# Self-attention projections moved between the head blocks, and the first two experts' rows gathered by a one-hot matrix product

## The diff under test

It has these parts.

- **Projections.** The order of the 12 projections becomes v0, v1, v2, q0, k0, v3, then q and k of block 1, 2, 3, all in banks 6 and 7 in turn. Only the first six come ahead of the blocks. q and k of block 1 follow the first scores; those of blocks 2 and 3 stand between `block_scores(u + 1)` and `block_values(u)` for u = 0 and 1. Within a block the transposes now come ahead of the next block's scores. On ScalarE the copies of these projections follow the exponentials, and the reciprocals of u-1 stand between the second and the third weights copy of u. As `TT` is still read, the attention's result goes to a tile of its own, `AO`.
- **Normalisation and gate.** VectorE normalises each block right after its statistics. The gates of three blocks go to bank 2 with a sigmoid of their own, the fourth to bank 3 with a second sigmoid.
- **The first experts' rows.** VectorE builds, from the slots, a matrix `OHF` for each token block with 176 columns (`FIRST`, the slots of experts 0 and 1 and 16 more). Four times four matmuls of `XL` with `OHF` give the first 176 columns of `XET` directly; ScalarE copies them from banks 0 and 1. pair_up(0) waits for these copies only. Chunk 0 is no longer loaded or transposed, chunk 1 gives only its columns from 176 on, and the one-hot transposes and chunks 1 and 2 come behind pair_up(0). The scatter is as before; SyncE also waits for the product before it loads chunks, as `XG` lies over `XL`.

```diff
+FIRST = 2 * CAP + TAIL
+XCH = [1] + [min((2 * CAP * (m + 1) + TAIL - 1) // P + 1, NXC) for m in range(1, NPAIR)] + [NXC]
+GRP = [3 + 3 * m + XCH[m] - XCH[0] for m in range(NPAIR + 1)]
+PROJ = [("v", 0), ("v", 1), ("v", 2), ("q", 0), ("k", 0), ("v", 3)] + [(a, u) for u in range(1, 4) for a in "qk"]
+PROJ_BANK = [6, 7, 6, 7, 6, 7, 6, 7, 6, 7, 6, 7]
-    put("slot", np.arange(CAP)[None, :])
+    put("slot", np.arange(FIRST)[None, :])
...
             eng.wait_ge(S_["st_x"], 16 * 2 * B)
+            eng.wait_ge(S_["first_ps"], 2)
             for h in range(NXC // 2):
-                load(XG[:, 2 * h:2 * h + 2, :], xgv[:, 2 * h:2 * h + 2, :], f"ld_xg{h}")
+                lo = max(2 * h, 1)
+                load(XG[:, lo:2 * h + 2, :], xgv[:, lo:2 * h + 2, :], f"ld_xg{h}")
...
+            for n in range(3):
+                projected(n)
+            columns(3, 5, "ta_ps", "ta_sb")
+            for n in range(3, 6):
+                projected(n)
+            eng.preload_act_table_set("natural_log_exp_and_others")
+            exponents(0)
+            projected(6)
+            projected(7)
+            for u in range(4):
+                weights(u, (0, 1))
+                if u:
+                    row_reciprocals(u - 1)
+                weights(u, (2, 3))
+                if u + 1 < 4:
+                    exponents(u + 1)
+                if u + 2 < 4:
+                    projected(8 + 2 * u)
+                    projected(9 + 2 * u)
...
-            eng.activation(PR[:, :, :], PS[:, 2, 0:B * E].rearrange("p (a b) -> p a b", b=E),
-                           ACT.Sigmoid).then_inc(S_["probs"], 1)
+            eng.activation(PR[:, 0:3, :], PS[:, 2, 0:3 * E].rearrange("p (a b) -> p a b", b=E), ACT.Sigmoid)\
+               .then_inc(S_["probs"], 1)
+            eng.wait_ge(S_["lg_ps"], 2)
+            eng.activation(PR[:, 3, :], PS[:, 3, 0:E], ACT.Sigmoid).then_inc(S_["probs"], 1)
+            for j in range(2):
+                eng.wait_ge(S_["first_ps"], j + 1)
+                eng.activation(XET[:, 2 * j:2 * j + 2, 0:FIRST], PS[:, j, 0:2 * FIRST]
+                               .rearrange("p (a b) -> p a b", b=FIRST), ACT.Copy).then_inc(S_["first_sb"], 1)
...
-                tt(TT[:, u, :], PS[:, 6, :], ARC, mul).then_inc(S_["ao_sb"], 1)
+                tt(AO[:, u, :], PS[:, 6, :], ARC, mul).then_inc(S_["ao_sb"], 1)
...
-                if b:
-                    normal(X, b - 1, 15 + b, done="xl")
-            normal(X, 3, 19, done="xl")
+                normal(X, b, 16 + b, done="xl")
...
             eng.tensor_copy(SCU[:, :, :], SC2[:, :, :]).then_inc(S_["slots"], 1)
+            eng.wait_ge(S_["av_ps"], 4)
+            for b in range(B):
+                link(ts(OHF[:, b, :], c("slot"), SC2[:, b, 0:1], None, ALU.is_equal))
+                eng.scalar_tensor_tensor(out=OHF[:, b, :], in0=c("slot"), scalar=SC2[:, b, 1:2], in1=OHF[:, b, :],
+                                         op0=ALU.is_equal, op1=add).then_inc(S_["ohf"], 1)
...
             def project(n):
+                a, u = PROJ[n]
+                if n >= 2:
+                    eng.wait_ge(S_["qkv_sb"], n - 1)
...
             def block_scores(u):
+                eng.wait_ge(S_["qkv_sb"], 5 if u == 0 else 6 + 2 * u)
...
             def block_values(u):
                 if u:
                     eng.wait_ge(S_["ao_sb"], u)
+                eng.wait_ge(S_["qkv_sb"], min(10 + 2 * u, 12))
...
             block_scores(0)
+            project(6)
+            project(7)
             for u in range(4):
+                block_transposes(u)
                 if u + 1 < 4:
                     block_scores(u + 1)
-                block_transposes(u)
+                if u + 2 < 4:
+                    if u:
+                        eng.wait_ge(S_["ao_sb"], u)
+                    project(8 + 2 * u)
+                    project(9 + 2 * u)
                 block_values(u)
...
+            eng.wait_ge(S_["tm_sb"], 1)
+            columns(2, 0, 2 * B, "tm_ps")
+            for b in range(B - 1):
+                last = gate(b)
+            last.then_inc(S_["lg_ps"], 1)
+            columns(3, 1, 2 * B, "tm_ps")
             gate(3).then_inc(S_["lg_ps"], 1)
...
-            for n in range(2):
-                row_columns(n, n)
+            eng.wait_ge(S_["ohf"], B)
+            for j in range(2):
+                for x in range(2):
+                    k = 2 * j + x
+                    for b in range(B):
+                        last = mm(PS[:, j, x * FIRST:(x + 1) * FIRST], XL[:, b, k * P:(k + 1) * P], OHF[:, b, :],
+                                  start=b == 0, stop=b == B - 1)
+                last.then_inc(S_["first_ps"], 1)
+            pair_up(0)
             eng.wait_ge(S_["ohl"], 1)
             for n, src in enumerate((OHM, OHT[0], OHT[1])):
...
-            pair_up(0)
```

More of the change, by code:

```diff
@@ L787, in row_reciprocals, with weights @@
                 eng.activation(ARC, ARC, ACT.Exp, scale=-1.0).then_inc(S_["a_rec"], 1)
-            for u in range(4):
-                for j in range(4):
-                    n = 4 * u + j
-                    eng.wait_ge(S_["a_shift"], n + 1)
-                    eng.activation(PB[:, j, :], PB[:, j, :], ACT.Exp, scale=SCALE).then_inc(S_["a_exp"], 1)
-                if u:
-                    row_reciprocals(u - 1)
-                for j in range(4):
-                    n = 4 * u + j
-                    eng.wait_ge(S_["pt_ps"], n + 1)
+            def weights(u, part):
+                for j in part:
+                    eng.wait_ge(S_["pt_ps"], 4 * u + j + 1)
                     if u and j == 0:
@@ L1448, in _ @@
             eng.wait_ge(S_["ta_sb"], B)
+            for n in range(3, 6):
+                project(n)
             eng.wait_ge(S_["f2_sb"], B)
-            for n in range(3, 12):
-                project(n)
-            eng.wait_ge(S_["qkv_sb"], 12)
             def block_scores(u):
+                eng.wait_ge(S_["qkv_sb"], 5 if u == 0 else 6 + 2 * u)
                 for j in range(4):
@@ L1513, in _ @@
                 for k in range(KD):
-                    last = mm(PS[:, 4 + b, :], TT[:, k, b * T:(b + 1) * T], WTR[:, 3, k, :], start=k == 0, stop=k == KD - 1)
+                    last = mm(PS[:, 4 + b, :], AO[:, k, b * T:(b + 1) * T], WTR[:, 3, k, :], start=k == 0, stop=k == KD - 1)
                 last.then_inc(S_["o_ps"], 1)
@@ L1517, in _ @@
                     columns(b - 2, b % 2, 2 * B, "tm_ps")
-            for b in range(2, B):
-                eng.wait_ge(S_["tm_sb"], b - 1)
-                columns(b, b % 2, 2 * B, "tm_ps")
-                gate(b - 2)
-            gate(2)
+            eng.wait_ge(S_["tm_sb"], 1)
[4 more added lines that the diff above has]
+            columns(3, 1, 2 * B, "tm_ps")
             gate(3).then_inc(S_["lg_ps"], 1)
@@ L1577, in pair_down @@
                 last.then_inc(S_["m2_ps"], 1)
-            for n in range(2):
-                row_columns(n, n)
+            eng.wait_ge(S_["ohf"], B)
[7 more added lines that the diff above has]
+            pair_up(0)
             eng.wait_ge(S_["ohl"], 1)
             for n, src in enumerate((OHM, OHT[0], OHT[1])):
-                eng.wait_ge(S_["tg_sb"], n + 1)
+                if n == 2:
+                    eng.wait_ge(S_["tg_sb"], 1)
                 for b in range(B):
```

51 lines of the change are left out of this document (25 added, 26 removed).

## The program it belongs to

```python
x = x + xattn(layernorm(x), ctx, ...)     # cross-attention with top-32 scores, a state-space filter, a feed-forward net
x = x + attn(layernorm(x), Wq, Wk, Wv, Wo)
x = x + ffn(layernorm(x), gate_w, w1, w2)
```

## The kernel as it stood

| | |
|---|---|
| median of 3 runs | 830.06 us (829.92 to 830.92) |
| the profiled execution | 831.57 us, of which the span of instructions 829.7 us |
| TensorE matmul busy | 681.4 us, 82% of the span |
| VectorE, ScalarE, GpSimd busy | 384.3, 271.4, 232.9 us |
| mean granted TensorE clock | 0.884 of full speed |
| moved by DMA | 133.15 MB |

### One profiled run, no edit

One profiled execution on the slowest core, in us unless ns is written; L12 is line 12 of the kernel. 1 busy time (PEld: TensorE's weight loads), 2 busy tenths in 40 slices (PEclk: granted clock), 3 DMA queues, 4 the chain that ended last, 5 costly groups with the idle time before them and its releaser, 6 DMA issues.

```text
span 829.7 us, 10035 instructions
## 1 busy us (share of the span) xinstructions
PE 681.4 (82%) x3820; PEld 316.6 (38%) x3820; DVE 384.3 (46%) x1176; ACT 271.4 (33%) x577; POOL 232.9 (28%) x146
## 2 busy tenths in 40 slices
PE   4969549838468699999999999787619999999996
PEld 2323225314244354444444444353413333333333
DVE  5988778978995616560003520271562100111104
ACT  1857689379678110013110011272200110110010
POOL 2488876747758910000000100000130000000012
PEclk9967668858568799999999999897759999999999
DMA  9870322403609350014032050004654899999924
GB/s 299 265 260 22 103 74 76 178 1 94 249 0 316 75 239 17 1 40 163 0 126 78 0 203 0 1 1 187 219 205 161 310 373 353 374 370 391 370 83 140
DMA packets 63649, 133.15 MB, mean 160 GB/s; under 512 B 8368, under 2 KB 18544, under 8 KB 63088
## 3 DMA queue, kind: packets, MB, share of 16 engines
q1 hardware_dynamic: 59200, 123.13, 41.1%
q0 software_dynamic: 1920, 6.29, 2.6%
q10 hardware_dynamic: 2480, 3.08, 1.2%
HBM read 122.07 MB, written 8.32 MB: 157 GB/s over the span
## 4 chain that ended last, share of the span: by engine, by line
PE 65%; ACT 11%; DVE 11%; DMA 6%; issue 3%; POOL 2%; SPq 1%; DVEq 0%; ACTq 0%; POOLq 0%
PE PS L1551 7%; PE PS L1401 7%; PE PS L1421 7%; PE PS L1569 7%; PE PS L1323 6%; PE PS L1177 4%; DMA AR<-in_ctxT 4%; PE PS L1210 4%; PE PS L1575 4%; PE PS L1438 3%; PE PS L1556 3%; PE PS L1253 3%; DVE AR L927 2%; PE PS L1227 2%; PE PS L1514 2%
## 5 line engine op out<-in xcount | busy, mean ns | idle before, releaser
L411 POOL TENSOR_TENSOR RS<-VE,CST 128x1 f32<-128x1 f32 (+1 forms) x18 | 11.2, 620 | 291.0 <-DVE VE L849 288.7
L1227 PE MATMUL PS<-AR,QT 32*128 32x512 f32 x128 | 44.2, 766 | 40.3 <-ACT AR L593 39.7
L1210 PE MATMUL PS<-AR,WK 128*128 128x512 f32 x96 | 58.7, 771 | 20.2 <-DMA AR<-in_ctxT 20.2
L1146 DVE COPY AR<-PS 128x512 f32<-128x512 f32 x10 | 6.8, 690 | 138.5 <-PE PS L1177 138.5
L886 DVE MAX8 KA<-AR 128x8 f32<-128x64 f32 x512 | 66.4, 209 | 2.3 <-issue 1.0
L560 POOL DMA_INDIRECT AR<-expert_rows,SLU x8 | 8.2, 1031 | 195.0 <-DMA expert_rows<-TT 192.9
L1401 PE MATMUL PS<-TT,AR 128*128 128x512 f32 (+2 forms) x144 | 55.5, 546 | 3.3 <-ACT TT L760 3.3
L1569 PE MATMUL PS<-AR,TT 128*32 128x512 f32 x512 | 56.4, 592 | 0.8 <-issue 0.8
L1551 PE MATMUL PS<-AR 128*32 128x512 f32 x512 | 56.7, 595 | 0.0
L1323 PE MATMUL PS<-AR 128*128 128x512 f32 x128 | 55.9, 593 | 0.9 <-ACT AR L738 0.8
L1421 PE MATMUL PS<-AR 128*128 128x512 f32 x128 | 55.5, 593 | 0.9 <-ACT AR L769 0.9
(11 more groups left out here) (286 smaller groups left out, 1190.1 us busy)
## 6 DMA issues: line engine op xcount, KB each, us to landing
AR<-in_w SPq DMA_DIRECT2D x32, 2048.0 KB, 12.0
AR<-in_ctxT SPq DMA_DIRECT2D x16, 768.0 KB, 7.9
AR<-in_ctx SPq DMA_DIRECT2D x16, 768.0 KB, 6.9
AR<-in_W SPq DMA_DIRECT2D x2, 4096.0 KB, 12.8
token_rows<-AR SPq DMA_DIRECT2D x1, 2560.0 KB, 10.7
AR<-token_rows SPq DMA_DIRECT2D x5, 512.0 KB, 6.4
X<-in_x SPq DMA_DIRECT2D x2, 1024.0 KB, 5.4
AR<-AR POOLq DMA_DIRECT2D x8, 256.0 KB, 4.0
```

What stands on the lines that cost most here:

```text
L1210: last = mm(PS[:, 4 + n % 2, :], WK[:, j, :], CXT[slot][:, j, :], start=j == 0, stop=j == KV - 1)
L1227: mm(PS[:, 2 * (k % 2) + j, :], QT[r, t], KT[b % 2][r, cols], start=True, stop=False)
```

## Forecast, written ahead of the run

TensorE was taken to lead the chain of waits, its holes in the attention blocks and routing. Terms -6.8 - 2.0 - 8.2 + 0.2 = -16.8 us gave a median of 813.3 us; forecast 809.5 to 817.5 (70%), range 808 to 819.

## Timing with the edit

Faster: a run takes 1.4% less time than it did.

The changed kernel takes **818.82 us** (816.78 to 819.07), the kernel before 830.13 in the same comparison: 11.3 us less; the ratio estimated from all runs is 0.9857 [0.9839, 0.9874]. The forecast was 813.3, 16.8 us less. The profiled execution takes 818.58 us with a span of 816.8 (before: 831.57 and 829.7). The spans differ by 12.9, and it is this 12.9 that can be followed through the trace. The first scores and the output projection come where the prediction put them (507.57 for 506.9, 564.72 for 564.85), and the best experts 2.3 us earlier than it had them (585.29 for 594.35 less the 6.8 of part A). Two items don't: the end of part C and the end of the kernel.

A forecast was written before the change was run, and what follows sets the result against it.

The forecast's parts named there:

- part A: Attention blocks: six projections moved between the blocks bring the output projection forward, -6.8 us (-5 to -9).
- part C: Routing to second expert pair: the first two experts' rows made by a one-hot product, -8.2 us (-5 to -11).
- rival 2: Attention blocks: ScalarE's projection copies hold values(u), 2 to 3 us more per cycle; 819 us, chance 9%.
- The cycle: Attention blocks: one round of transposes, next scores, two projections, the wait for their copy, and values; 14.4 us.
- Rival 1: Attention blocks: TensorE's clock falls to half in two cycles, costing 25 us; 838 us, chance 4%.
- Part B: Gates and normalisation ahead of the best experts: split gates and prompt normalisation start MAX8 earlier, -2.0 us (0 to -2.2).
- and 0.3 of handover: Between product and first expert matmul: 0.3 us of handover, beside 0.46 for the second copy to SBUF.
- the prediction's own sign: Routing: the first expert matmul comes 11 to 12 us after the slots are written, with no DMA ahead.
- Hidden: the scatter and the gathered loads: First two expert pairs: scatter and gathered loads cost nothing, the first rows having 7.7 us of cover.
- Rival 3: Block ends, output projection or product: the clock stays full, 4 to 7 us less; 808 us, chance 14%.
- rival 4: Expert stage: the scatter loses its cover or weights hold the stage, part C gives nothing; 821 us, chance 3%.
- The +0.2 for the wider constant: Kernel start: 48 KB more in the second transfer, ahead of the context, costs 0.2 us (0 to 0.6).

## Looking back

### Why the prediction was right and wrong

The time, 818.82 us, lies in the range (808 to 819), at its upper edge, and outside the 809.5 to 817.5 of the forecast proper. The range reached that far for rival 2, which did not happen; that the number still falls in it is partly luck. The sign and the mechanisms of A, B and C were right; the size of part C, and an end of the kernel taken as unchanged, were not.

**Part A held, step by step.** First scores at 506.9 were predicted and came at 507.57, 0.59 of it the offset ahead of the change. The cycle was to take 14.4 us and took 14.13 and 14.19, values(3) ran at half clock (1.93 for the 32 records that take 1.08), the output projection was put at 564.85 and came at 564.72. Alone it gave 6.5 of 6.8 us. Rival 1 did not happen: clock 1.00 from 507.57 to 551.00, with a hand-over between PSUM banks at every group. The rule of the Trainium skill that stood beside it (page "TensorE: Matmul & The Clock Gate", section "A second HAM failure mode: psum-queue depth-cycling") was not borne out in these blocks. Rival 2 did not happen either: the wait for a projection copy is 0.69 us, below the 0.95 that was in the sum.

**Part B was right and somewhat small.** From the output projection to the best experts it gained 2.4 us where the output projection took 12.26 us in both (24.68 to 22.27 in the second trace of the changed kernel, 565.53 to 587.80), and 3.4 where it took 10.57 in both (23.96 with part A alone, 20.57 with all), against the 2.0 predicted and a bound of 2.2. In the pair with 12.26 the predicted step gave what was predicted, MAX8 1.54 us behind the start of the sigmoid's table load instead of 3.52; the rest is the table load itself, 20.73 us behind the projection's start instead of 21.16.

**Part C failed in one term**: "and 0.3 of handover" behind the product. The one-hot tiles took 2.87 us from the slots to the product (predicted 3.35), the product 6.60, and 7.07 to 7.24 in the other traces of the same order (predicted 7.3), the copy 0.46 (predicted 0.46), and the gap between the first two pairs 5.57 (predicted 5.5). But from the product's end to the first expert matmul there are 3.57 us, not 0.76. After that idle the first expert line runs in part at half clock, 8.68 us where it took 7.22. The first expert matmul comes 13.04 us behind the slots, where the prediction's own sign was 11 to 12. Together 2.8 + 1.5, less the 1.2 gained in tiles and product, are the 3.1 us by which C fell short (5.15 instead of 8.2). The run with the extra matmuls confirms it from the other side: with full clock and a copy 1.6 us late, C gives 35.80 - 26.14 = 9.7 us. The term was bounded by hand-overs of stretches in which GpSimd did nothing; beside its indirect transfers, where this one lies, the trace of before had no ScalarE instruction to show. "Hidden: the scatter and the gathered loads" was argued from its data alone, and that was true: no engine waited for the gathered rows. Its cost came by another way, on an engine that does not touch those rows. It also corrects a sentence ahead of the prediction, that between engines only semaphores hold anything back: this copy was late with no semaphore that the profile can name.

**A term was missing**: the end. The text carried a gain made ahead of the expert stage unchanged to the end of the kernel. The expert stage did carry it, but the end gave 3.3 us back: the combining matmuls start 0.95 us later against the second pair and take 9.42 us instead of 7.15, since TensorE's clock had fallen (its first record pair 2.07 us); why it fell there and not before the change stays open. The trace of before had the warning in it, gaps of 0.8 us that wait for nothing in the last 64 records of TensorE, but I read the expert stage only up to 802 us.

The sum, with what was measured: -6.9 - 4.1 - 5.15 + 3.3 = -12.9 us of the spans. Rival 3 is there in part (a faster output projection in three traces), rival 4 not: the weights never held a pair. The +0.2 for the wider constant can't be told: q0's projection starts anywhere from 494.92 to 500.16 us in these traces, and part A alone, without that constant, has it at 497.15, as late as the changed kernel.

### What to carry to other kernels

A transfer that is "hidden" is hidden for its data, not for its neighbours: what an engine starts while GpSimd issues indirect transfers may begin late, here by 1 to 3 us, so a hand-over on the critical path belongs ahead of them or behind them; what is put beside them in its place pays instead, as the first pair did when the scatter was moved. Read the gaps that wait for nothing ("issue", "remote") in the trace of before, and price every new step against what will run beside it. A gain is not carried to the end by itself: follow it past the last stage, with the clock that the engine will have there; some matmuls that nobody reads, put into a wait ahead of a short critical product, gained 4 to 5 us here.

### What the runs showed of the hardware

**Late starts beside GpSimd's indirect transfers.** ScalarE's second copy began 3.50 to 4.97 us behind the first one's end in the eight traces in which the scatter ran beside it (the product was done 1.6 to 3.1 us earlier), and on time without it. VectorE's came 0.9, 1.4 and 1.7 us late; the two engines' ranges touch, so the runs don't show that VectorE suffers less. TensorE's 32 records of the first pair took 6.30 us beside the moved scatter and 3.64 without it. Its last records, beside the gather, came in the changed kernel in handfuls of three or four that start 1.41 to 1.44 us apart (796.94, 798.35, 799.78, 801.21, 802.65); without it all 64 took 3.66 us. It is not plain DMA traffic, since TensorE does not mind that; the kernel before, in the expert stage (columns as above):

```profile
751.00:765.00 14.00, 13.65 (x148) 5.62 (x140) 2.58 (x4) 0.87 (x2) 0.00 (x0) 1.00 1.03 396
```

TensorE busy for 13.65 of 14.00 us beside 396 GB/s. Not everything beside them is late: the first copy of the product came within some 0.2 us of its half of the product (estimated as sixteen records from the product's start), and TensorE's last line runs its first 39 to 51 records in one row, 48 of them in 3.09 us in the changed kernel. By which path GpSimd's instructions delay the others (the supply of their instructions, or the signals between engines) no run here tells; it stays open.

**The 1.3 us by which the gather started late.** The gather waits for the stores of the seventh pair. The queue list of the changed kernel over 788.0 to 788.5 us shows another transfer landing there (queue, kind: packets, MB, share of 16 engines):

```profile
q8 instruction: 1, 0.02, 11.8%
```

In the kernel with 72 more matmuls the like packet lands at 796.0 to 796.5:

```profile
q8 instruction: 1, 0.02, 10.9%
```

The two kernels differ in TensorE's program alone, and it is these packets that moved against the rest, so they go with it. The Trainium skill, page "Runtime: NRT & Kernel Launch", section "Instruction fetch mechanics", says that an engine's instructions are refilled in blocks of 16 KiB over a DMA queue of its own, and that the cost of this is mostly hidden; the size agrees (30 packets, 0.49 MB over the kernel), and whether the cost stays hidden here is what the next numbers bear on. In the changed kernel the packet falls beside the last store, issued until 787.90, and the gather starts 3.28 us after that; in the other it lands some 6 us after the last store, and the gather starts 1.96 us after it (790.11 to 792.07), as before the change (804.11 to 806.06). The other traces in which the gather waits for that store go the same way: where a packet ran within 1 us of the last store's issue, the gather came 3.26 to 3.63 us behind it, and where none did, 1.95 to 1.96. That the packet delays the store's landing is argued from this, and one shift of the program is in line with it; it was not tried by itself.
